# Two-layer macaron block on 8 cores: the first feed-forwards load four row tiles ahead, a tile's transposes move between the halves of its product, and the weights of Q and K are loaded in the projection phase

## The chip, the cores and the metric

The kernel runs on the 8 cores of one Trainium2 chip. Every core computes one of the 8 sequences by itself; the cores exchange nothing. Each core has five engines with a queue of instructions each: TensorE (PE in the profile, its weight loads PEld), VectorE (DVE), ScalarE (ACT), GpSimd (POOL) and SyncE (SP, which only issues DMAs). The metric is the device time of the slowest core in microseconds (us).

## The reference, cut to what matters

x is [8, 4096, 1024] float32, one [4096, 1024] slice for each core. Layer 0 is feed-forward, attention, feed-forward, and both feed-forwards are the same function with the same weights:

```
x = x + 0.5 * _L0_ffn_ref(_layernorm(x), W1, b1, W2, b2, scale)
x = x + _L0_attn_ref(_layernorm(x), c_attn_w, c_attn_b, c_proj_w, c_proj_b)
x = x + 0.5 * _L0_ffn_ref(_layernorm(x), W1, b1, W2, b2, scale)
...
def _L0_ffn_ref(x, W1, b1, W2, b2, scale):
    lt = x[:, 1:17, :]                       # 16 tokens of the sequence
    even, odd = lt[:, ::2, :], lt[:, 1::2, :]
    m1 = (even[:, :4, :, None] * odd[:, :4, None, :]).reshape(Bx, Hx, Dx)
    m2 = (even[:, 4:, :, None] * odd[:, 4:, None, :]).reshape(Bx, Dx, Hx)
    h = gelu(einsum('bsd,hd->bsh', x, W1) + scale * einsum('bsd,bhd->bsh', x, m1) + b1)
    return einsum('bsh,oh->bso', h, W2) + scale * einsum('bsh,boh->bso', h, m2) + b2
```

The attention (Q, K, V with rotary embedding, causal softmax, output projection) and layer 1 (two spectral feed-forwards around a Mamba2 block) are not touched.

## The kernel before

The program is a row of phases with a barrier of all engines between them: the first feed-forward (class `Ffn0`, tag `f0a`), the projections (`phase_qkv`), the softmax (`phase_softmax`), the second feed-forward (`Ffn0`, tag `f0b`), then the spectral, convolution and state-space phases of layer 1. Inside a phase every engine runs its own list in the order of the code, and semaphores (`Sig`; a `wait_ge` waits for a count) tie the lists together. There is no scheduler: the order of the code is the order on the engine.

**A feed-forward.** The 4096 rows are 32 tiles of 128 rows, four tiles to a block, 8 blocks. A row tile t is loaded (`RowNorm.load`, SP), its mean and variance are taken (`stats`, DVE), its reciprocal root (`root`, three small operations on POOL), it is normalized to bf16 into one of two `xn` slots (`normal`, ACT), transposed by eight TensorE operations into a PSUM bank (`turn`), and copied to the transposed block `xlt` (`copy`, DVE). The block's hidden layer takes 256 matmuls (line L554) with a gelu on ACT (L609) after every eight. The second product (L583; L565 in block 0) goes tile by tile, two halves of 32 matmuls each, in banks 4 and 5; DVE adds each half to the residual in `xr` (L687), after POOL has added the bias (L448). During block b the four tiles of block b+1 are normalized, turned and copied: one turn behind each tile of the second product. The next block's first product waits for the copy of its last tile.

**The start of a feed-forward.** W1 and W2 are folded with m1 and m2 on the way in: 64 chunks of 512 KB (`weights(n)`), 32 of W1, then 32 of W2, go through eight staging places, and DVE folds each one (L654, L668). For the fold the even tokens have to be spread over all partitions (`sel`, eight matmuls L529, `even_copy` on ACT and DVE), the odd tokens picked as columns (`oc`), and the 16 token rows of tile 0 stored once to `eo_hbm`, from where the later half is read back. In the kernel before that store (L476) reads the `xn` slot of tile 0, and ACT normalizes tile 2 into that slot only once the store has landed. Tiles 2 and 3 are loaded into the same two `xin` slots as tiles 0 and 1, after these are normalized, and behind six of the weight chunks in SP's queue. The fold of a chunk frees its staging place: from chunk 8 on, `weights(n)` waits for fold n-4.

**The end of the first feed-forward.** When the last hidden layer is done, POOL issues from within its list the loads of the projections' weights into the room of W1 (`load_projections`): V's in eight parts, the output projection's, and Q's and K's (`wqkt`, 1024 x 2048, float32 in memory and bf16 in SBUF). The projections begin with a fold of V's weights into the output projection's (L845, 128 matmuls), between whose groups the first four tiles are turned; then a bias product (L853), and only then the first product that reads Q's and K's weights (L871).

Of the kernel before, what the change touches and what calls it, by code (L numbers as in the profile page):

```python
# [353 lines left out]
class Ffn0:  # L354
# [3 lines left out]
    def __init__(self, g, tag, src, dst, w1, late=None):  # L358
# [15 lines left out]
        self.sel = self.w2[:, 27 * 1024:27 * 1024 + 512]  # L374
        self.xl1 = self.w2[:, 28 * 1024:32 * 1024]
        self.small = [dma_sig(g, tag + f"_small{i}", 1) for i in range(2)]
        self.staged = [dma_sig(g, tag + f"_staged{i}", 15) for i in range(4)]
# [16 lines left out]
        self.r_bias = Sig(g, tag + "_res_bias", 32)  # L394
        self.r_out = [dma_sig(g, tag + f"_res_store{i}", 16) for i in range(2)]

    def chunk(self, n):
# [30 lines left out]
    def gpsimd(self, h):  # L428
        h.tensor_copy(self.sel.rearrange("p (v w) -> p v w", v=4),
                      self.g.sb["idb"][:, 1:9:2].unsqueeze(2).broadcast_to([128, 4, 128])  # L430
                      ).then_inc(*self.sel_made.inc)
        for t in range(8):
            self.ln.root(h, t)
# [19 lines left out]
    def sync(self, h):  # L453
# [14 lines left out]
        ln.load(h, 0)  # L468
        ln.load(h, 1)
        h.dma_start(out=self.b1[:, :], in_=dr["b1_pp"]).then_inc(*self.small[0].inc)  # L470
        h.dma_start(out=self.sc[:, :], in_=dr["scale_pp"]).then_inc(*self.small[1].inc)
        for n in range(6):
            weights(n)
        ln.load(h, 2)
        ln.load(h, 3)
        h.dma_start(out=dr["eo_hbm"], in_=ln.xn[1:17, 0:1024]).then_inc(*self.eo_out.inc)  # L476
        for n in range(6, 64):
            weights(n)
# [41 lines left out]
    def tensor(self, h):  # L520
# [13 lines left out]
        for b in range(8):  # L534
# [38 lines left out]
            for i in range(4):  # L573
                for half in range(2):
# [12 lines left out]
                    mm.then_inc(*self.o_mm.inc)  # L587
                if b < 7:
                    if b == 1 and i == 0:
                        h.wait_ge(*self.o_add(3, 1))  # L590
                    ln.turn(h, b * 4 + 4 + i, 6 + i % 2)

    def scalar(self, h):
# [5 lines left out]
        h.wait_ge(*self.e_mm(7))  # L599
        h.wait_ge(*self.eo_out(0))  # L600
        ln.normal(h, 2)
# [16 lines left out]
    def vector(self, h):  # L618
# [8 lines left out]

        ln.stats(h, 0)
        ln.stats(h, 1)
        copy(0)  # L630
# [7 lines left out]
        copy(1)  # L638
        ln.stats(h, 2)
        ln.stats(h, 3)  # L640
        h.wait_ge(*self.oc_done(0))
# [32 lines left out]
        for b in range(8):  # L674
# [3 lines left out]
            for i in range(4):  # L678
# [6 lines left out]
                for half in range(2):  # L685
# [4 lines left out]
                        op0=ALU.mult, op1=ALU.add).then_inc(*self.o_add.inc)  # L690
                if 0 < b < 7:
                    copy(t + 4)

# [23 lines left out]
def load_projections(g, late):  # L717


    wqk, wvs, wpj = late  # L720

    def load(h, to):
        for m in range(8):
            h.dma_start(out=to[:, 16384 + m * 1024:17408 + m * 1024].rearrange(
                            "p (k w) -> p k w", k=8),
                        in_=g.dr["wv"].rearrange("(k p) d -> p k d", p=128)
                        [:, :, m * 128:(m + 1) * 128]).then_inc(*wvs.inc)
        h.dma_start(out=to[:, 24576:32768].rearrange("p (k d) -> p k d", k=8),
                    in_=g.dr["wprojt"].rearrange("(k p) d -> p k d", p=128)).then_inc(*wpj.inc)
        h.dma_start(out=to[:, 0:16384].rearrange("p (k d) -> p k d", k=8),  # L730
                    in_=g.dr["wqkt"].rearrange("(k p) d -> p k d", p=128)).then_inc(*wqk.inc)
    return load


def phase_qkv(g, kt, low, wload, src):
# [13 lines left out]

    small = [dma_sig(g, f"qkv_small{i}", 1) for i in range(3)]  # L750
    bvb_done = Sig(g, "qkv_bvb_done", 8)
    f_mm = Sig(g, "qkv_fold_mm", 8, 2)
# [12 lines left out]
    with nc.Block() as block:  # L765
        @block.gpsimd
        def _(h):
            for t in range(4):
                ln.root(h, t)
# [1822 lines left out]
def build_program():  # L2592
    nc = bass.Bass("TRN2", target_bir_lowering=False, dynamic_dma_scratch_size=16384)
    with ExitStack() as es:
# [4 lines left out]
        x0, xa, xb = g.dr["x0"], g.dr["xa_hbm"], g.dr["xb_hbm"]  # L2599
        wload = [g.keep(dma_sig(g, f"projection_load{i}", n)) for i, n in enumerate((1, 8, 1))]  # L2600
        with g.room():
# [48 lines left out]
```

## Time and profile before

| | |
|---|---|
| time of the runs shown | median 4756.15 us of 3 (4595.47 to 4781.61) |
| profiled execution, its own time | 4600.18 us |
| its span, slowest core (core 3) | 4598.6 us; cores 4573.5 to 4598.6 |
| granted clock of TensorE, core 3 | 0.972 of full speed |
| busy: PE, DVE, ACT, POOL | 4236.6, 1762.0, 1500.2, 1385.4 us |
| first feed-forward (0 to 967 us) | PE busy 913.93 us |
| second feed-forward (1914 to 2871 us) | PE busy 911.87 us |

A line of a timeline is: start in us, length in us, engine, line of the kernel, operation, tile written and tiles read, shape, xcount of instructions merged into the line; in brackets the idle time of the engine just ahead of the line and what released it. A line of the waits is: engine, tile and line that waited, what released it, us in total, times, longest. A DMA issue is: tile written and read, issuing queue, count, KB, median us from issue to landing. The profiled execution is that of core 3, the slowest.

### The profile page before, as it was taken

What the parts mean: (1) busy time and instruction counts of PE and PEld (TensorE: products, weight loads), DVE (VectorE), ACT (ScalarE), POOL (GpSimd) and SP (SyncE); (2) the same over time, 40 slices, a digit from 0 to 9 for tenths busy, and PEclk for the clock granted to TensorE, in tenths of its full rate; (3) what the DMA queues carried; (4) which work ended last, traced back from release to release, by engine and by line L of the source; (5) the groups of instructions that cost most, each with busy time, mean ns of one, the idle gap of its engine ahead of it and who ended that gap; (6) DMA issues with size and microseconds to landing.
All of it is one profiled execution on the core that took longest, in us unless ns stands there. A gap on an engine that the chain in (4) does not pass through costs nothing. (4 is left out here: it accounts for less than half of the span.)

```text
span 4598.6 us, 69091 instructions; the slowest of 8 cores (4573.5 to 4598.6 us)
## 1 busy us (share of the span) xinstructions
PE 4236.6 (92%) x24076; PEld 2103.3 (46%) x24076; DVE 1762.0 (38%) x3210; ACT 1500.2 (33%) x2289; POOL 1385.4 (30%) x1307
## 2 busy tenths in 40 slices
PE   6999999989997999799999999899989967888888
PEld 2444444434443444344444444444456644444444
DVE  5411111016554454471111110344245545666664
ACT  3222222212321222222222221444334445555554
POOL 1111111115452332012111111433100027777785
PEclk8999999999998999899999999999999978999999
DMA  7611111173326532282111112733222153222221
GB/s 220 188 57 58 57 59 55 42 135 117 114 99 197 186 133 80 80 287 89 55 55 55 56 55 97 177 117 136 83 69 65 47 161 109 81 94 90 81 95 60
DMA packets 175517, 470.35 MB, mean 102 GB/s; under 512 B 34480, under 2 KB 59056, under 8 KB 174544
## 3 DMA queue, kind: packets, MB, share of 16 engines
q1 hardware_dynamic: 149056, 430.01, 27.9%
q0 software_dynamic: 26128, 35.93, 4.2%
q8 instruction: 205, 3.36, 0.3%
q14 instruction: 128, 1.05, 0.1%
HBM read 342.76 MB, written 140.18 MB: 105 GB/s over the span
## 5 line engine op out<-in xcount | busy, mean ns | idle before, releaser
L554 PE MATMUL p<-sb_f0a_xlt,sb_low 128*128 128x512 bf16 x2048 | 450.6, 382 | 20.0 <-DVE sb_low L654 11.4
L554 PE MATMUL p<-sb_f0b_xlt,sb_mamba_xlt 128*128 128x512 bf16 x2048 | 449.9, 381 | 16.0 <-DVE sb_f0b_xlt L625 8.5
L583 PE MATMUL p<-sb_f0a_w,sb_f0a_ht 128*128 128x512 bf16 x1792 | 390.8, 379 | 3.8 <-DVE sb_f0a_xr L687 3.8
L583 PE MATMUL p<-sb_f0b_w,sb_f0b_ht 128*128 128x512 bf16 x1792 | 390.8, 379 | 3.0 <-DVE sb_f0b_xr L687 3.0
L609 ACT ACTIVATE sb_f0a_ht<-p,sb_f0a_b 128x512 bf16<-128x512 f32 x256 | 175.9, 687 | 522.6 <-PE p L554 522.6
L609 ACT ACTIVATE sb_f0b_ht<-p,sb_f0b_b 128x512 bf16<-128x512 f32 x256 | 176.0, 687 | 514.8 <-PE p L554 514.8
L554 PEld LDWEIGHTS p<-sb_f0a_xlt,sb_low 128*128 128x128 bf16 x2048 | 200.4, 98 | 266.3 <-issue 31.6
L554 PEld LDWEIGHTS p<-sb_f0b_xlt,sb_mamba_xlt 128*128 128x128 bf16 x2048 | 200.4, 98 | 261.4 <-issue 25.7
L583 PEld LDWEIGHTS p<-sb_f0a_w,sb_f0a_ht 128*128 128x128 bf16 x1792 | 174.5, 98 | 211.6 <-issue 4.5
L583 PEld LDWEIGHTS p<-sb_f0b_w,sb_f0b_ht 128*128 128x128 bf16 x1792 | 174.4, 98 | 211.0 <-issue 3.7
L1125 PE MATMUL p<-sb_kt,sb_sm_q 128*128 128x512 bf16 (+3 forms) x1152 | 243.3, 369 | 19.3 <-DMA sb_sm_q<-q_hbm 19.3
L1159 PE MATMUL p<-sb_low,sb_sm_pt 128*128 128x512 bf16 x1056 | 245.1, 381 | 3.2 <-DVE sb_sm_pt L1220 3.2
L1411 PE MATMUL p<-sb_sp_wz,sb_mamba_xlt 128*128 128x512 bf16 x1024 | 233.7, 388 | 12.0 <-DVE sb_mamba_xlt L1523 12.0
L1649 PE MATMUL p<-sb_mamba_wx,sb_mamba_xlt 128*128 128x512 bf16 x1024 | 241.1, 379 | 0.1
L871 PE MATMUL p<-sb_qkv_xlt,sb_low 128*128 128x512 bf16 x1024 | 223.7, 379 | 13.6 <-ACT sb_qkv_xlt L894 9.9
L2201 PE MATMUL p<-sb_sd_wo,sb_sd_gt 128*128 128x512 bf16 x1024 | 232.3, 380 | 0.0
L960 DVE SCALAR_TENSOR_TENSOR sb_qkv_tmp<-p,sb_qkv_bqk,sb_qkv_cs 128x512 f32<-128x512 f32 x256 | 173.7, 744 | 132.8 <-PE p L871 132.1
L1185 ACT ACTIVATE sb_sm_p<-p,sb_sm_st 128x512 bf16<-128x512 f32 (+2 forms) x144 | 92.2, 649 | 357.3 <-DVE sb_sm_st L1213 357.3
L687 DVE SCALAR_TENSOR_TENSOR sb_f0b_xr<-p,sb_f0b_xr 128x512 f32<-128x512 f32 x64 | 43.2, 690 | 371.1 <-PE p L583 335.6
L687 DVE SCALAR_TENSOR_TENSOR sb_f0a_xr<-p,sb_f0a_xr 128x512 f32<-128x512 f32 x64 | 43.4, 690 | 369.6 <-PE p L583 319.4
L312 DVE BATCH_NORM_STATS2 sb_f0a_ln_st<-sb_f0a_ln_xin 128x6 f32<-128x512 f32 x64 | 41.0, 683 | 347.4 <-DMA sb_f0a_ln_xin<-x 347.4
L2235 PE MATMUL p<-sb_sd_wm,sb_sd_xl 128*128 128x512 bf16 x512 | 122.3, 383 | 56.0 <-ACT sb_sd_xl L2384 32.0
(281 smaller groups left out, 6728.6 us busy)
## 6 DMA issues: line engine op xcount, KB each, us to landing
sb_sd_xs<-xs_hbm SPq DMA_DIRECT2D x32, 560.0 KB, 4.3
sb_f0a_ln_xin<-x SPq DMA_DIRECT2D x32, 512.0 KB, 6.1
sb_f0a_xr<-x SPq DMA_DIRECT2D x32, 512.0 KB, 5.8
xa_hbm<-sb_f0a_xr SPq DMA_DIRECT2D x32, 512.0 KB, 2.9
sb_qkv_ln_xin<-xa_hbm SPq DMA_DIRECT2D x32, 512.0 KB, 3.5
sb_sm_x<-xa_hbm SPq DMA_DIRECT2D x32, 512.0 KB, 5.6
xb_hbm<-sb_sm_x SPq DMA_DIRECT2D x32, 512.0 KB, 3.2
sb_sm_fold_w<-dft_w SPq DMA_DIRECT2D x32, 512.0 KB, 7.7
```

The lines of the kernel that those rows point to most:

```text
L554: mm = h.matmul(ps[n % 4][:, :], self.w1[:, k * 4096 + ht * 128:k * 4096 + ht * 128 + 128], xl[:, k * 512:(k + 1) * 512], start=(k == 0), ...
L583: mm = h.matmul(ps[4 + half][:, :], self.ht[:, k * 512 + i * 128:k * 512 + i * 128 + 128], self.w2[:, k * 1024 + half * 512:k * 1024 + hal ...
L609: h.activation(out=self.ht[:, ht * 512:(ht + 1) * 512], in_=ps[(b * 32 + ht) % 4][:, :], func=AF.Gelu, bias=self.b1[:, ht:ht + 1]).then_in ...
L871: mm = h.matmul(ps[qk * 2 + part][:, :], wqk[:, k * 2048 + m * 128:k * 2048 + m * 128 + 128], xl[:, k * 512:(k + 1) * 512], start=(k == 0) ...
L960: h.scalar_tensor_tensor(tmp[qk * 4 + j][:, :], src_ps[:, :], bias, cs_, op0=ALU.add, op1=ALU.mult).then_inc(*rot.inc)
L1125: mm = h.matmul(ps[j][:, 0:w], q[:, (tq % 4) * 1024 + c * 128:(tq % 4) * 1024 + c * 128 + 128], kt[:, c * T + a * 128:c * T + e * 128], st ...
L1159: mm = h.matmul(ps[4 + half][:, :], pt[:, c0:c0 + 128], v[:, k * 1024 + half * 512:k * 1024 + half * 512 + 512], start=(k == units[u][1]), ...
L1185: h.activation(out=p[:, c0:c0 + w], in_=ps[j][:, 0:w], func=AF.Exp, bias=col(u, NM), accum_out=col(u, BS + j)).then_inc(*ex.inc)
L1411: mm = h.matmul(ps[2 + n % 3][:, :], xlv[:, k, b, r, :], wzv[:, k, q * 512:q * 512 + 512], start=(k == 0), stop=(k == 7))
L1649: mm = h.matmul(ps[n % 2][:, 0:w], xlv[:, k, b, r, :], wv[i][:, k, :], start=(k == 0), stop=(k == 7))
L2201: mm = h.matmul(ps[3 + 3 * j][:, :], gt[:, (n % 2) * 2048 + c * 128:(n % 2) * 2048 + c * 128 + 128], wo[:, c * 1024 + j * 512:c * 1024 + j ...
L2235: mm = h.matmul(p[:, :], xl[:, c0:c0 + 128], wm[:, c * 1024 + half * 512:c * 1024 + half * 512 + 512], start=(c == 0), stop=(c == 7))
```

## The change

Three things are changed.

(1) At the start of both feed-forwards tiles 2 and 3 get a place of their own, in the room of W2's chunks 20 to 23, and are loaded directly behind tiles 0 and 1, ahead of the weights. The token rows are copied by POOL to a small tile `eo` (in the room of W2's chunk 24), and the store reads that; ACT and SP wait for the copy (`eo_cp`). DVE takes the statistics of all four tiles at the beginning.

(2) In blocks 1 to 6 a tile's turn stands between the two halves of the second product and not behind them, and DVE's copy stands between the two adds.

(3) The load of Q's and K's weights leaves the end of the first feed-forward and is issued by POOL as the first thing in the projections. `load_tables`, the second feed-forward's late load, is as before.

```
+        self.eo = self.w2[0:32, 24 * 1024:25 * 1024]
...
+        self.ln.x_of, self.ln.ready = self.x_of, self.x_ready
...
+    def x_of(self, t):
+        if t in (2, 3):
+            return self.w2[:, (16 + 2 * t) * 1024:(18 + 2 * t) * 1024].bitcast(F32)
+        return self.ln.slot(t)
...
     def gpsimd(self, h):
...
-        for t in range(8):
+        self.ln.root(h, 0)
+        self.ln.root(h, 1)
+        h.wait_ge(*self.ln.normed(0))
+        h.tensor_copy(self.eo, self.ln.xn[0:32, 0:1024]).then_inc(*self.eo_cp.inc)
+        h.wait_ge(*self.eo_cp(0))
+        for t in range(2, 8):
             self.ln.root(h, t)
...
     def sync(self, h):
...
         ln.load(h, 0)
         ln.load(h, 1)
+        h.dma_start(out=self.sc[:, :], in_=dr["scale_pp"]).then_inc(*self.small[1].inc)
+        for t in (2, 3):
+            h.dma_start(out=self.x_of(t), in_=self.src[t * 128:(t + 1) * 128, :]
+                        ).then_inc(*self.x_in[t - 2].inc)
         h.dma_start(out=self.b1[:, :], in_=dr["b1_pp"]).then_inc(*self.small[0].inc)
-        h.dma_start(out=self.sc[:, :], in_=dr["scale_pp"]).then_inc(*self.small[1].inc)
-        for n in range(6):
+        for n in range(8):
             weights(n)
-        ln.load(h, 2)
-        ln.load(h, 3)
-        h.dma_start(out=dr["eo_hbm"], in_=ln.xn[1:17, 0:1024]).then_inc(*self.eo_out.inc)
-        for n in range(6, 64):
+        h.wait_ge(*self.eo_cp(0))
+        h.dma_start(out=dr["eo_hbm"], in_=self.eo[1:17, :]).then_inc(*self.eo_out.inc)
+        for n in range(8, 64):
             weights(n)
...
     def tensor(self, h):
...
                     mm.then_inc(*self.o_mm.inc)
-                if b < 7:
-                    if b == 1 and i == 0:
-                        h.wait_ge(*self.o_add(3, 1))
-                    ln.turn(h, b * 4 + 4 + i, 6 + i % 2)
+                    if b < 7 and half == 0:
+                        if b == 1 and i == 0:
+                            h.wait_ge(*self.o_add(3, 1))
+                        ln.turn(h, b * 4 + 4 + i, 6 + i % 2)
...
     def scalar(self, h):
...
-        h.wait_ge(*self.eo_out(0))
+        h.wait_ge(*self.eo_cp(0))
         ln.normal(h, 2)
...
     def vector(self, h):
...
-                if 0 < b < 7:
-                    copy(t + 4)
+                    if 0 < b < 7 and half == 0:
+                        copy(t + 4)
...
 def load_projections(g, late):
...
-        h.dma_start(out=to[:, 0:16384].rearrange("p (k d) -> p k d", k=8),
-                    in_=g.dr["wqkt"].rearrange("(k p) d -> p k d", p=128)).then_inc(*wqk.inc)
...
 def phase_qkv(g, kt, low, wload, src):
...
         @block.gpsimd
         def _(h):
+            h.dma_start(out=wqk.rearrange("p (k d) -> p k d", k=8),
+                        in_=dr["wqkt"].rearrange("(k p) d -> p k d", p=128)).then_inc(*wload[0].inc)
             for t in range(4):
                 ln.root(h, t)
```

DVE's list at the start of the first feed-forward before (`sb_f0a_ht`, `sb_f0a_xr` and half of `sb_f0a_xlt` are the staging places of the weights, `sb_low` is W1, `sb_f0a_erow` the spread even tokens):

```order
L625 COPY sb_f0a_xlt<-p 128x8x128
L633 TENSOR_SCALAR sb_f0a_oc<-sb_f0a_xlt,sb_f0a_scale 128x64
L426 CAST sb_f0a_erow<-p 128x512 x4
L625 COPY sb_f0a_xlt<-p 128x8x128
L312 BN_STATS sb_f0a_ln_st<-sb_f0a_ln_xin 128x6 x2
L315 BN_AGGR sb_f0a_ln_mv<-sb_f0a_ln_st 128x2
L312 BN_STATS sb_f0a_ln_st<-sb_f0a_ln_xin 128x6 x2
L315 BN_AGGR sb_f0a_ln_mv<-sb_f0a_ln_st 128x2
L654 SCALAR_TENSOR_TENSOR sb_low<-sb_f0a_erow,sb_f0a_oc,sb_f0a_ht 128x1024
L625 COPY sb_f0a_xlt<-p 128x8x128
L654 SCALAR_TENSOR_TENSOR sb_low<-sb_f0a_erow,sb_f0a_oc,sb_f0a_ht 128x1024
L625 COPY sb_f0a_xlt<-p 128x8x128
```

The same stretch now, from the statistics of tile 2 on (`sb_f0a_w` is the room of W2, where tiles 2 and 3 lie):

```order
L312 BN_STATS sb_f0a_ln_st<-sb_f0a_w 128x6 x2
L315 BN_AGGR sb_f0a_ln_mv<-sb_f0a_ln_st 128x2
L312 BN_STATS sb_f0a_ln_st<-sb_f0a_w 128x6 x2
L315 BN_AGGR sb_f0a_ln_mv<-sb_f0a_ln_st 128x2
L647 COPY sb_f0a_xlt<-p 128x8x128
L655 TENSOR_SCALAR sb_f0a_oc<-sb_f0a_xlt,sb_f0a_scale 128x64
L441 CAST sb_f0a_erow<-p 128x512 x4
L647 COPY sb_f0a_xlt<-p 128x8x128
L674 SCALAR_TENSOR_TENSOR sb_low<-sb_f0a_erow,sb_f0a_oc,sb_f0a_ht 128x1024
L647 COPY sb_f0a_xlt<-p 128x8x128
L674 SCALAR_TENSOR_TENSOR sb_low<-sb_f0a_erow,sb_f0a_oc,sb_f0a_ht 128x1024
L647 COPY sb_f0a_xlt<-p 128x8x128
```

The statistics of tiles 2 and 3 have moved from behind the second copy to ahead of the first.

TensorE's list at the end of block 1 before, from the third tile's product (L583) to the next block's first product (L554):

```order
L583 MATMUL p<-sb_f0a_w,sb_f0a_ht 128x512 x64
L346 MATMUL p<-sb_idb,sb_f0a_ln_xn 128x128 x8
L583 MATMUL p<-sb_f0a_w,sb_f0a_ht 128x512 x64
L346 MATMUL p<-sb_idb,sb_f0a_ln_xn 128x128 x8
L554 MATMUL p<-sb_f0a_xlt,sb_low 128x512 x256
```

The same place now:

```order
L605 MATMUL p<-sb_f0a_w,sb_f0a_ht 128x512 x64
L346 MATMUL p<-sb_idb,sb_f0a_ln_xn 128x128 x8
L605 MATMUL p<-sb_f0a_w,sb_f0a_ht 128x512 x64
L346 MATMUL p<-sb_idb,sb_f0a_ln_xn 128x128 x8
L605 MATMUL p<-sb_f0a_w,sb_f0a_ht 128x512 x32
L576 MATMUL p<-sb_f0a_xlt,sb_low 128x512 x256
```

The last turn of a block (L346) now has 32 matmuls between it and the next block's first product; before there was none.

POOL's list at the end of the first feed-forward before (the `BRANCH` rows are the end of one phase and the start of the next):

```order
L724 DMA sb_low<-wv 128x8x128 x8
L728 DMA sb_low<-wprojt 128x8x1024
L730 DMA sb_low<-wqkt 128x8x2048
L448 TENSOR_TENSOR sb_f0a_xr<-sb_f0a_xr,sb_f0a_erow 128x1024 x2
L695 UNCONDITIONAL_BRANCH
L155 ISA
L766 UNCONDITIONAL_BRANCH
L322 TENSOR_SCALAR sb_qkv_ln_mv<-sb_qkv_ln_mv 128x1
```

The same place now:

```order
L744 DMA sb_low<-wv 128x8x128 x8
L748 DMA sb_low<-wprojt 128x8x1024
L468 TENSOR_TENSOR sb_f0a_xr<-sb_f0a_xr,sb_f0a_erow 128x1024 x2
L715 UNCONDITIONAL_BRANCH
L155 ISA
L785 UNCONDITIONAL_BRANCH
L787 DMA sb_low<-wqkt 128x8x2048
L322 TENSOR_SCALAR sb_qkv_ln_mv<-sb_qkv_ln_mv 128x1
```

The load of `wqkt` has moved past the last two bias adds and the phase's end, to ahead of the first root of the projections.

## Rows read from the trace of the kernel before

**Rows 1.** Waits of TensorE, 200 to 960 us (first feed-forward, blocks 1 to 7).
```profile
PE p L554 <- DVE sb_f0a_xlt L625: 7.2, 6, 1.2
```
**Rows 2.** Waits of TensorE, 2100 to 2872 us (second feed-forward).
```profile
PE p L554 <- DVE sb_f0b_xlt L625: 7.3, 6, 1.2
```
**Rows 3.** Timeline of TensorE, end of block 1 of the first feed-forward.
```profile
269.23 0.61 PE L346 MATMUL p<-sb_idb,sb_f0a_ln_xn 128*128 128x128 bf16 x8
269.68 13.98 PE L583 MATMUL p<-sb_f0a_w,sb_f0a_ht 128*128 128x512 bf16 x64
283.49 0.61 PE L346 MATMUL p<-sb_idb,sb_f0a_ln_xn 128*128 128x128 bf16 x8
285.30 15.05 PE L554 MATMUL p<-sb_f0a_xlt,sb_low 128*128 128x512 bf16 x69 [1.20 <-DVE sb_f0a_xlt L625]
```
**Rows 4.** Timeline of VectorE, first tile of block 1 (both halves added).
```profile
240.32 1.29 DVE L687 SCALAR_TENSOR_TENSOR sb_f0a_xr<-p,sb_f0a_xr 128x512 f32<-128x512 f32 x2 [4.00 <-POOL sb_f0a_xr L448]
```
**Rows 5.** Timeline of ScalarE, tiles 8 and 9 normalized in block 1.
```profile
226.90 2.36 ACT L336 ACTIVATE sb_f0a_ln_xn<-sb_f0a_ln_xin,sb_f0a_ln_rs 128x1024 bf16<-128x1024 f32 x2
```
**Rows 6.** Timeline of VectorE, start of the first feed-forward.
```profile
8.04 1.29 DVE L312 BATCH_NORM_STATS2 sb_f0a_ln_st<-sb_f0a_ln_xin 128x6 f32<-128x512 f32 x2 [8.04 <-DMA sb_f0a_ln_xin<-x]
...
10.55 1.29 DVE L312 BATCH_NORM_STATS2 sb_f0a_ln_st<-sb_f0a_ln_xin 128x6 f32<-128x512 f32 x2 [0.92 <-DMA sb_f0a_ln_xin<-x]
...
15.09 0.69 DVE L625 COPY sb_f0a_xlt<-p 128x1024 bf16<-128x1024 bf16 x1 [2.94 <-PE p L346]
...
19.32 0.69 DVE L625 COPY sb_f0a_xlt<-p 128x1024 bf16<-128x1024 bf16 x1
23.82 1.29 DVE L312 BATCH_NORM_STATS2 sb_f0a_ln_st<-sb_f0a_ln_xin 128x6 f32<-128x512 f32 x2 [3.80 <-DMA sb_f0a_ln_xin<-x]
...
32.56 2.47 DVE L654 SCALAR_TENSOR_TENSOR sb_low<-sb_f0a_erow,sb_f0a_oc,sb_f0a_ht 128x1024 bf16<-128x1024 bf16 x2
```
**Rows 7.** Timeline of GpSimd, start of the first feed-forward.
```profile
3.59 0.61 POOL L429 COPY sb_f0a_w<-sb_idb 128x512 bf16<-128x512 bf16 x1 [0.73 <-POOLq L157]
...
25.58 0.22 POOL L322 TENSOR_SCALAR sb_f0a_ln_mv<-sb_f0a_ln_mv 128x1 f32<-128x1 f32 x1 [11.88 <-DVE sb_f0a_ln_mv L315]
...
57.10 1.10 POOL L322 TENSOR_SCALAR sb_f0a_ln_mv<-sb_f0a_ln_mv 128x1 f32<-128x1 f32 x1 [27.91 <-DVE sb_f0a_ln_mv L315]
```
**Rows 8.** Timeline of ScalarE, tile 2 normalized.
```profile
27.11 1.24 ACT L336 ACTIVATE sb_f0a_ln_xn<-sb_f0a_ln_xin,sb_f0a_ln_rs 128x1024 bf16<-128x1024 f32 x1 [8.44 <-POOL sb_f0a_ln_rs L327]
```
**Rows 9.** Timeline of VectorE, start of the second feed-forward.
```profile
1934.99 0.68 DVE L625 COPY sb_f0b_xlt<-p 128x1024 bf16<-128x1024 bf16 x1
...
1944.94 2.47 DVE L654 SCALAR_TENSOR_TENSOR sb_mamba_xlt<-sb_f0b_erow,sb_f0b_oc,sb_f0b_ht 128x1024 bf16<-128x1024 bf16 x2
```
**Rows 10.** Timeline of all engines, first feed-forward to projections.
```profile
986.31 4.00 PE L845 MATMUL p<-sb_low 128*128 128x512 bf16 x9 [18.34 <-PEq L157]
```
**Rows 11.** Timeline of GpSimd, end of the first feed-forward.
```profile
921.39 0.94 POOL L730 DMA_DIRECT2D sb_low<-wqkt  x1
```
**Rows 12.** DMA issues of that load, with its time to landing.
```profile
sb_low<-wqkt POOLq DMA_DIRECT2D x1, 4096.0 KB, 63.2
```
**Rows 13.** Timeline of all engines, second feed-forward to the spectral phase.
```profile
2875.47 29.47 PE L1435 MATMUL p<-sb_mamba_xlt 128*128 128x512 bf16 x128 [4.79 <-PEq L157]
```
**Rows 14.** Timeline of TensorE in the projections: fourth turn, first product of Q.
```profile
1014.58 0.61 PE L346 MATMUL p<-sb_idb,sb_qkv_ln_xn 128*128 128x128 bf16 x8
...
1023.17 13.97 PE L871 MATMUL p<-sb_qkv_xlt,sb_low 128*128 128x512 bf16 x64 [1.08 <-DVE sb_attn_b L941]
```
**Rows 15.** DMA queues, 969 to 970 us: packets, MB, share of 16 engines.
```profile
q0 software_dynamic: 38, 0.16, 95.4%
```
**Rows 16.** DMA queues, 974 to 975 us (q0 is POOL's, q1 is SP's).
```profile
q0 software_dynamic: 29, 0.12, 84.5%
q1 hardware_dynamic: 28, 0.11, 30.1%
```
**Rows 17.** DMA issues of the first feed-forward's last store (968 to 970 us).
```profile
xa_hbm<-sb_f0a_xr SPq DMA_DIRECT2D x1, 512.0 KB, 10.7
```

More of the change, by code:

```diff
@@ L375, in __init__ @@
         self.xl1 = self.w2[:, 28 * 1024:32 * 1024]
+        self.eo = self.w2[0:32, 24 * 1024:25 * 1024]
+        self.eo_cp = Sig(g, tag + "_eo_copy", 1)
+        self.x_in = [dma_sig(g, tag + f"_x_load_two{i}", 1) for i in range(2)]
+        self.ln.x_of, self.ln.ready = self.x_of, self.x_ready
         self.small = [dma_sig(g, tag + f"_small{i}", 1) for i in range(2)]
@@ L395, in __init__, with x_ready @@
         self.r_out = [dma_sig(g, tag + f"_res_store{i}", 16) for i in range(2)]
+    def x_of(self, t):
+        if t in (2, 3):
+            return self.w2[:, (16 + 2 * t) * 1024:(18 + 2 * t) * 1024].bitcast(F32)
+        return self.ln.slot(t)
+    def x_ready(self, t):
+        if t in (2, 3):
+            return self.x_in[t - 2](0)
+        return self.ln.loaded[t % 2](t // 2 if t < 2 else t // 2 - 1)
     def chunk(self, n):
@@ L626, in copy @@
                           ln.copy_in(t, 6 + t % 2)).then_inc(*ln.copied.inc)
-        ln.stats(h, 0)
-        ln.stats(h, 1)
+        for t in range(4):
+            ln.stats(h, t)
         copy(0)
@@ L638, in vector @@
         copy(1)
-        ln.stats(h, 2)
-        ln.stats(h, 3)
         h.wait_ge(*self.oc_done(0))
@@ L717, in load_projections @@
 def load_projections(g, late):
-    wqk, wvs, wpj = late
+    wvs, wpj = late
     def load(h, to):
@@ L750, in phase_qkv @@
     small = [dma_sig(g, f"qkv_small{i}", 1) for i in range(3)]
+    wload = [dma_sig(g, "qkv_w_load", 1)] + wload
     bvb_done = Sig(g, "qkv_bvb_done", 8)
@@ L2599, in build_program @@
         x0, xa, xb = g.dr["x0"], g.dr["xa_hbm"], g.dr["xb_hbm"]
-        wload = [g.keep(dma_sig(g, f"projection_load{i}", n)) for i, n in enumerate((1, 8, 1))]
+        wload = [g.keep(dma_sig(g, f"projection_load{i}", n)) for i, n in enumerate((8, 1))]
         with g.room():
```

## The prediction

> **What bounds the kernel now.** I read the busy table first: TensorE works for most of the span in both feed-forwards, so only places where it stands still can give time, and the change touches three. The waits of TensorE show the first: six times in each feed-forward it waits 1.2 us for DVE's copy of a block's last transposed tile, 7.2 and 7.3 us in all [rows 1, 2]. The timeline shows how: the turn starts at 283.49, the next block's product at 285.30 [rows 3]. The second is the start of a feed-forward. DVE idles before the statistics of tile 2, which start at 23.82, because that tile was loaded late; POOL's root follows at 25.58, ACT's normalization at 27.11, and DVE reaches the third fold only at 32.56 [rows 6 to 8]. From there folds pace TensorE, since each frees the place for a later weight chunk. The third is the end of the first feed-forward: TensorE stands still for 18.34 us [rows 10]. The load of Q's and K's weights, issued at 921.39, took 63.2 us, so it landed at 984.6; TensorE starts 1.7 us after [rows 10 to 12], and on the other seven cores too the phase begins directly behind that landing. The last store was there earlier: issued in 968 to 970, it took 10.7 us [rows 17]. After the second feed-forward, where the late loads are small and have landed, the same gap is 4.79 us [rows 13]. So the barrier waits for POOL's load although nobody needs it yet.
>
> **The turns.** Removed: at each of 12 block ends, the stretch from the last turn to the next product, 285.30 - 283.49 = 1.81 us. Added: that turn between two halves, where it moves the product behind it by 269.68 - 269.23 = 0.45 us [rows 3]. Net 1.36 us, times 12 = 16.3 us. The copy is covered: half a tile lasts 13.98 / 2 = 7.0 us, and DVE's add and copy take some 0.7 us each. In DVE's list the copy now precedes the second half's add; it waits for a turn that is over by then. What is late next at a block's start is the first tile's add: DVE waits 4.00 us for POOL and starts at 240.32 [rows 4], and TensorE waits for it in the second tile. That time is set by the loads of the next tiles, not by the turn, and I leave it. The bounds: if other waits took over, nothing would be left of the 16.3; if only the 1.2 us waits went, 14.5 remain [rows 1, 2].
>
> **The start of the first feed-forward.** Moved: the loads of tiles 2 and 3 go ahead of eight weight loads, and their statistics to ahead of DVE's first copy. In the trace tile 1 came 10.55 - 8.04 = 2.5 us after tile 0 [rows 6]. At that spacing tile 3 lands at 15.6, its statistics end at 17.2, and the copy at 15.09 starts 2.1 us late; if the tiles come as fast as DVE takes them (1.6 us each, from 12.15), 0.3 us late. I take 1.0, since the small load of the scale still stands among them. The second copy then starts at 20.3 instead of 19.32. From there copy, fold, copy, fold, copy stand in a row, 0.6 + 1.2 + 0.6 + 1.2 + 0.6 = 4.3 us (start to start, half of 2.47 for a fold), and the third fold starts at 24.6. Before: 32.56. Gain 7.9 us, between 6.8 and 8.6. Everything behind (chunk 8 waits for the fold of chunk 4, and so on) is the same chain and shifts with it, TensorE included.
>
> The other edits here cost nothing that I can find. POOL's copy of the token rows is 1,024 columns; 512 took 0.61 us [rows 7], so 1.2 us. Behind it in POOL's list are the roots of tiles 2 to 7. Tile 0 is normalized by about 13.9, so the roots of tiles 2 and 3 (1.3 us each) end near 18, when ACT still spreads the even tokens. SP's new wait for that copy stands before the store and chunk 8, and chunk 8 waits for fold 4 anyway. The weights land later by two tiles. At 2.5 us apart the first would land at 18.1, before its fold at 21, but the eighth at 35.6, 5 us after its turn; the trace's folds of these chunks wait for no load, and I take no loss. That 5 us is the lower end for the gain here.
>
> POOL's small operations can be slower: one took 1.10 us beside DVE's folds and 0.22 beside DVE's statistics [rows 7]. In the new order they stand beside statistics and copies, so I take the fast price. The Trainium skill (SBUF — State Buffer, Terms) says that DVE and GpSimd arbitrate for one port pair that is held for a full instruction, the loser blocking. By that rule alone the six root operations would each lose most of a DVE operation, and each start would gain about 0.8 us less; the row beside the statistics speaks against it, the row beside the folds for it.
>
> **The start of the second feed-forward.** The same with warm loads: no delay of the second copy at 1934.99, plus 4.3 us for the row of five and 0.3 for ACT's normalization and the turn: 1939.6 instead of 1944.94 [rows 9]. Gain 5.3 us, between 4.3 and 5.6.
>
> **The load of Q's and K's weights.** Removed: the barrier's wait. The gap shrinks from 18.34 to 4.79, 13.5 us [rows 10, 13]. Added: POOL's issue (0.94 us [rows 11]) ahead of its roots, hidden, since these wait for tiles. The load itself now runs while the projections load their first tiles, and this costs. Alone it moves 38 packets in a microsecond; beside SP's queue both get 28 to 29 [rows 15, 16], so a tile of 128 packets of SP's takes 4.7 us, and a single one, issued beside this load, lands after 10.7 us [rows 17]. Count from TensorE's start (986.31 before). SP issues the projection bias and tiles 0 and 1 at once: tile 0 would land at +16 if the other load ran from the start, somewhat sooner since it needs some microseconds to begin: +15, and tile 1 4.7 later, +19.7. From a tile's statistics to the end of its normalization takes 27.11 + 1.24 - 23.82 = 4.5 us [rows 6, 8]. Tile 0 is normalized at +19.5; only then tile 2 is issued, lands 10.7 later at +30.2, and tile 3 behind it at +34.9, normalized at +39.4. Then comes the fourth turn. Before, it began at 1014.58 and the first product of Q at 1023.17, 8.6 us later [rows 14]. So that product starts at +48.0; before at +36.9. Cost 11.1 us, net gain 13.5 - 11.1 = 2.4 us. The 1,024 packets of the load are through by about +38, so it is the tiles that are late, not the weights. The bounds: if the tiles are not held up at all, the load's own landing near +38 costs 1 us and 12.5 remain; if they must all wait until it is through (1,024 / 38 = 27 us), tile 0 lands near +34, the same steps with free loads end at +56, and the place loses 5.6 us.
>
> The trace's rows bear both ways on a rule of the Trainium skill (DMA: Bandwidth & Descriptors, Rules for kernel authors): to overlap a DMA with compute, issue it early and wait late. By that rule the old place was the right one and the move only costs the 11.1 us. The trace disagrees for the barrier, which waited for the early load.
>
> **The sum.** 16.3 + 7.9 + 5.3 + 2.4 = 31.9 us. The profiled execution took 4600.18 us (span 4598.6, 1.6 around it): 4600.2 - 31.9 = 4568.3. That execution lies 156 us below the median of the runs shown and 5 above the fastest; sum and range are for executions like it.
>
> **The rivals.**
> The tiles get through: if POOL's load begins late or SP's queue is favoured, the last term is 7 to 12.5 instead of 2.4, and the time 4558 to 4564. For: such a load takes some microseconds to start. Against: one for one in [rows 16].
> The load starves the tiles: the last term is -5.6, 4576. For: POOL's packets take three times the engines' share of SP's [rows 16]. Against the same counts.
> The change doesn't do what it says at the barrier: something else holds the gap at 18.34, and the 11.1 us come on top: 4600.2 - 29.5 + 11.1 = 4582. Against: the gap of 4.79 after the second feed-forward. The skill's rule above would end here.
> The turns give nothing, because the first tile's add [rows 4] or another wait takes their place: 4600.2 - 15.6 = 4585.
> Slower than before: the turn inside the block's first tile waits for the normalization of the next block's first tile, and TensorE stands still in mid tile. That normalization begins at 226.90 and takes 1.2 us [rows 5]; the turn comes 7.0 us into the second product, which starts not more than 0.8 us before 226.90, so it has 5 us of slack. Each microsecond beyond costs 12. It decides where it eats the 31.9 us: 31.9 / 12 + 5 = 7.7 us late. At 9 us: 4600.2 - 31.9 + 48 = 4616. Against: nothing in the change delays that normalization.
>
> **How the numbers follow.** The forecast has 0.50, the tiles getting through 0.18, starving 0.12, no smaller gap 0.05, turns without gain 0.08, slower 0.04, and 0.03 for what I haven't thought of. The range: the most (8.6 + 5.6 + 16.3 + 12.5 = 43) gives 4557, the least with the turns intact (about 4 + 4.3 + 14.5 - 5.6 = 17) gives 4583, and 4585 is the case without turns; executions of one kernel differ by 5 us here (4595.5, 4600.2) and a new one may by twice that. So 4547 to 4595. Two per cent, 92 us, is about what a measurement of this kernel can tell from no change. No case comes near it on the fast side, and only the last could on the slow side: faster 0.01, same 0.97, slower 0.02.
>
> **What would show it.** Right: no wait of L576 for the copy of `xlt` in blocks 2 to 7; the third fold near 24.6 and 5 us earlier in the second feed-forward; a gap near 5 us ahead of the projections, and the first product of Q some 48 us behind their start, with TensorE waiting at the turns for ACT. Wrong: folds 3 to 7 waiting for weight loads; a gap still near 18 us; the first product of Q waiting for its weights and not for the tiles.

## The result and the profile after

After took 4563.57 us (median of six; 4554.99 to 4830.59), before 4675.81 us in the same comparison. The ratio of the comparable executions is 0.9931, 95% interval 0.9910 to 0.9952: of 4600.2 us that is 31.7 us (22 to 41), a gain, but under the 2% that counts as a difference here. Two of the three times of before that were shown (4756.15 and 4781.61) are over 3% longer than the fastest, and in every execution of before that long whose cores are on record at least half of the chip had a lower clock; such halves (mean granted clock of the four cores under 0.957) are left out everywhere below. After's profiled execution took 4559.74 us, span 4558.2.

TensorE's waits of after, 190 to 949 us, and of the second feed-forward:
```profile
PE p L605 <- DVE sb_f0a_xr L707: 3.5, 5, 1.9
...
PE p L605 <- DVE sb_f0b_xr L707: 0.5, 1, 0.5
```
The waits for the transposed tile [rows 1, 2] are gone; the waits for VectorE's sums in `xr` are no new ones (before had 3.8 and 3.0 us of them in these stretches). TensorE's timeline of after at the end of block 1:
```profile
266.61 0.61 PE L346 MATMUL p<-sb_idb,sb_f0a_ln_xn 128*128 128x128 bf16 x8
267.06 7.07 PE L605 MATMUL p<-sb_f0a_w,sb_f0a_ht 128*128 128x512 bf16 x31
273.96 2.32 PE L576 MATMUL p<-sb_f0a_xlt,sb_low 128*128 128x512 bf16 x10
```
The turn stands between the halves, and the next block's product follows the second half without a pause [rows 3].

VectorE's timeline of after, starts of the two feed-forwards (tile 2's statistics, the second copy, the third fold; then the second copy and the third fold):
```profile
13.85 1.29 DVE L312 BATCH_NORM_STATS2 sb_f0a_ln_st<-sb_f0a_w 128x6 f32<-128x512 f32 x2 [2.15 <-DMA sb_f0a_w<-x]
...
20.19 0.68 DVE L647 COPY sb_f0a_xlt<-p 128x1024 bf16<-128x1024 bf16 x1
...
24.37 2.48 DVE L674 SCALAR_TENSOR_TENSOR sb_low<-sb_f0a_erow,sb_f0a_oc,sb_f0a_ht 128x1024 bf16<-128x1024 bf16 x2
...
1913.58 0.69 DVE L647 COPY sb_f0b_xlt<-p 128x1024 bf16<-128x1024 bf16 x1 [0.16 <-PE p L346]
...
1917.77 2.47 DVE L674 SCALAR_TENSOR_TENSOR sb_mamba_xlt<-sb_f0b_erow,sb_f0b_oc,sb_f0b_ht 128x1024 bf16<-128x1024 bf16 x2
```
The third fold moved from 32.56 [rows 6] to 24.37 (24.86 on core 3, the core of the rows); 24.6 was forecast. The folds 3 to 8 wait for no weight load, so that sign of being wrong did not come. From the second copy to the third fold it now takes 4.2 us in both, where it took 13.2 and 10.0 [rows 6, 9].

TensorE's timeline of after, first feed-forward to the first product of Q:
```profile
955.12 2.72 PE L866 MATMUL p<-sb_low 128*128 128x512 bf16 x6 [5.29 <-PEq L157]
...
974.15 0.61 PE L346 MATMUL p<-sb_idb,sb_qkv_ln_xn 128*128 128x128 bf16 x8 [3.46 <-ACT sb_qkv_ln_xn L336]
...
990.25 1.01 PE L346 MATMUL p<-sb_idb,sb_qkv_ln_xn 128*128 128x128 bf16 x8 [6.45 <-ACT sb_qkv_xlt L915]
...
1005.48 2.75 PE L892 MATMUL p<-sb_qkv_xlt,sb_low 128*128 128x512 bf16 x12 [1.05 <-DVE sb_attn_b L962]
```
DMA issues of after, 954 to 957 us (KB each, us to landing):
```profile
sb_low<-wqkt POOLq DMA_DIRECT2D x1, 4096.0 KB, 39.1
sb_qkv_ln_xin<-xa_hbm SPq DMA_DIRECT2D x2, 512.0 KB, 15.3
```
The gap fell from 18.34 [rows 10] to 5.29 us. TensorE then waits at the turns for tiles that land late, and the first product of Q stands 50.4 us behind the projections' start, where it stood 36.9 us behind it [rows 10, 14]. Means over the eight cores of the two traces: gap 16.6 to 5.5, first product of Q at +36.9 to +47.8, so the place as a whole gained 0.2 us. Also in the mean, the start of the first feed-forward (to block 1) gained 10.5 us, that of the second 7.8, and blocks 1 to 7 gained 10.0 and 9.3.

### The profile page after: what moved, and what is told of

It is laid out like the page before. It is cut to its first block and busy times, and to the rows that moved or that the text cites. A ratio compares the mean times of both kernels' runs of the same rounds, so it can differ in the third digit from the quotient of the medians.

```text
span 4558.2 us, 68646 instructions; the slowest of 8 cores (4535.2 to 4558.2 us)
## 1 busy us (share of the span) xinstructions
PE 4199.4 (92%) x23627; PEld 2102.3 (46%) x24076; DVE 1761.6 (39%) x3210; ACT 1498.8 (33%) x2289; POOL 1387.2 (30%) x1309
## 3 DMA queue, kind: packets, MB, share of 16 engines
q14 instruction: 128, 1.05, 0.1%
## 5 line engine op out<-in xcount | busy, mean ns | idle before, releaser
L576 PE MATMUL p<-sb_f0b_xlt,sb_mamba_xlt 128*128 128x512 bf16 x2006 | 445.6, 380 | 13.2 <-DVE sb_mamba_xlt L674 8.5
L576 PEld LDWEIGHTS p<-sb_f0b_xlt,sb_mamba_xlt 128*128 128x128 bf16 x2048 | 200.5, 98 | 255.3 <-issue 17.5
L1146 PE MATMUL p<-sb_kt,sb_sm_q 128*128 128x512 bf16 (+2 forms) x1129 | 239.0, 368 | 19.6 <-DMA sb_sm_q<-q_hbm 18.5
L1432 PE MATMUL p<-sb_sp_wz,sb_mamba_xlt 128*128 128x512 bf16 x1001 | 228.9, 384 | 13.5 <-DVE sb_mamba_xlt L1544 12.1
L1146 PEld LDWEIGHTS p<-sb_kt,sb_sm_q 128*128 128x128 bf16 x1152 | 110.2, 99 | 134.3 <-issue 24.1
```

The lines of the kernel that those rows point to most:

```text
L576: mm = h.matmul(ps[n % 4][:, :], self.w1[:, k * 4096 + ht * 128:k * 4096 + ht * 128 + 128], xl[:, k * 512:(k + 1) * 512], start=(k == 0), ...
L1146: mm = h.matmul(ps[j][:, 0:w], q[:, (tq % 4) * 1024 + c * 128:(tq % 4) * 1024 + c * 128 + 128], kt[:, c * T + a * 128:c * T + e * 128], st ...
L1432: mm = h.matmul(ps[2 + n % 3][:, :], xlv[:, k, b, r, :], wzv[:, k, q * 512:q * 512 + 512], start=(k == 0), stop=(k == 7))
```

## Experiments

Chips differ and single executions scatter, so beside the ratios I use the spans of the pairs of cores (0 and 1, 2 and 3, and so on) in undisturbed halves. In each kernel most pairs lie close together; some lie 17 us or more above the mean of the rest, in most kernels at a mean granted clock lower by 0.006 to 0.009. The first kind is called usual pairs below, the second lower pairs. The table has the mean span of the usual pairs in us (standard error 0.7 to 1.9 us), and how many of all pairs were lower ones. Comparison 1 is that of the result; 2 to 5 are the experiments in the order of this section, each on one chip (3 and 4 on the same one), with before beside them.

| kernel | comparison 1 | 2 | 3 | 4 | 5 |
|---|---|---|---|---|---|
| before | | 4585.3, 0/22 | 4585.0, 21/78 | 4587.7, 13/46 | 4587.2, 2/74 |
| after | 4547.3, 0/20 | | 4548.2, 5/12 | 4548.5, 20/32 | 4550.4, 17/40 |
| turns | | 4568.5, 1/16 | | | |
| starts | | 4565.1, 2/18 | | | |
| load | | 4584.3, 1/24 | | | |
| half load | | 4545.4, 5/22 | | | |
| TensorE's turns alone | | | 4590.8, 12/44 | | |
| tiles first | | | 4547.7, 14/30 | | |
| both | | | 4538.5, 12/30 | 4537.5, 7/14 | |
| no load | | | | | 4549.0, 6/34 |
| one pause | | | | | 4553.0, 7/34 |

After is 36.8, 39.2 and 36.8 us shorter than before beside it in comparisons 3 to 5.

**The parts alone** (each is before with one part of the diff; for turns, starts, load and the half load no ratio is on record).

Turns: the last two hunks of `tensor` and `vector`.

> The kernel before with the second part alone (turns and their copies between the halves of a tile's product). From the trace of after, blocks 1 to 7 of the two feed-forwards took 10.0 and 9.3 us less than before in the mean over the cores. Theory: all of that is the turns', so this kernel is about 19 us (0.42%) faster than before, TensorE has no idle time ahead of a turn that waits for a copy, and the starts and the gap ahead of the projections (mean 16.6 us) stay. First rival: the sum on record was right at 16.3 us, and the other 3 us come from the starts. Second rival: the turns only move TensorE's wait to another place (the copy of the next tile), 0 to 5 us.

Measured: 16.8 us less than before. From one block's first product to the next's, blocks 1 to 6 took 112.75 and 112.50 us in the mean in the two feed-forwards, in before 114.22 and 113.97: 1.47 us each, times 12 is 17.6. Block 7, which has no turn, took 110.67 in both. The sum's 16.3 was about right, and the theory's 19 too much: part of what blocks 1 to 7 gained in after comes with the starts (below).

TensorE's turns alone:
```
-                if b < 7:
+                    if b < 7 and half == 0:
                         ln.turn(h, b * 4 + 4 + i, 6 + i % 2)
 (vector: copy(t + 4) stays behind both halves)
```

> The kernel before with TensorE's turns alone between the halves; VectorE's copies stay where they were, behind the second half's sum. Theory: the wait ahead of the next block is for the last tile's copy, and this copy still stands behind the sum that waits for the second half's last product: TensorE waits about as long at a block's start as before (7.2 us in 6 waits), and the kernel gains 0 to 5 us of the 16 to 18 of the turns with their copies. Rival: the turn's place on TensorE is what counts, and VectorE's copy follows soon enough: 14 us or more.

Ratio 1.0003 (0.9973 to 1.0032). Its waits of TensorE, 200 to 966 us:
```profile
PE p L554 <- DVE sb_f0a_xlt L625: 9.9, 6, 1.7
```
Longer than in before [rows 1], and a block takes 114.36 and 114.29 us; the usual pairs are 5.8 us longer than those of before. So the rival falls. The whole gain hangs on the copy's place in VectorE's list: behind the second half's sum it can't start before TensorE has finished.

Starts: the hunks of `x_of`, `x_ready`, `gpsimd`, `sync`, the statistics.

> The kernel before with the first part alone (four tiles loaded at once at the start of both feed-forwards). Theory: the starts are worth what they showed beside the other parts, 10.5 us in the first feed-forward and about 7.3 us in the second, together about 18 us (0.39%); first product of H at the same place as in after. Rival: the sum on record, 13.2 us. Second rival: tiles that are loaded early only make the first weights land later, so that the third fold is not earlier, under 3 us.

Measured: 20.2 us less by the spans. In its trace block 1 starts 8.3 us earlier, the second feed-forward's start is 6.8 us shorter, and the blocks give 2.4, for which I have no cause: 17.5 in all. Both are nearer to the theory's 18 than to the 13.2 on record. The first product of H stands at a mean of 24.4 us, as in after (24.3).

Load: the hunks of `load_projections` and `phase_qkv`.

> The kernel before with the third part alone (the load of Q's and K's weights issued at the start of the projections). Theory: the phase's end waits for the load that GpSimd issued, so the gap ahead of the projections falls from a mean of 16.6 to about 5.5 us; but the load then shares the DMA engines with the four x tiles, and the first product of Q comes 48 us after the projections' start where it came 37 us after it: net 0 to 2 us, no change that can be measured. First rival: the tiles are not what Q waits for, Q stays at +37 to +40, gain 9 to 13 us. Second rival: the phase's end waits for the last store of x and not for the load: the gap stays at 16 to 18 us and the kernel is about 11 us slower.

Measured: 1.0 us less, which is nothing. TensorE's timeline, core 0:
```profile
968.69 15.31 PE L846 MATMUL p<-sb_low 128*128 128x512 bf16 x62 [4.81 <-PEq L157]
987.32 0.61 PE L346 MATMUL p<-sb_idb,sb_qkv_ln_xn 128*128 128x128 bf16 x8 [3.32 <-ACT sb_qkv_ln_xn L336]
...
1003.01 1.01 PE L346 MATMUL p<-sb_idb,sb_qkv_ln_xn 128*128 128x128 bf16 x8 [6.04 <-ACT sb_qkv_xlt L895]
...
1018.43 1.89 PE L872 MATMUL p<-sb_qkv_xlt,sb_low 128*128 128x512 bf16 x8 [1.08 <-DVE sb_attn_b L942]
```
The gap is 4.8 us on every core that can be read, and the first product of Q stands at +47.7 in the mean of the undisturbed cores. Both rivals fall: the phase's end does wait for the load, and the tiles do pay for it. The load held the phase's end in two ways. In the five kernels that have all of it there (before, turns, starts, TensorE's turns alone, no load) the last store of x took 9.0 to 11.6 us to land, in the others 2.6 to 3.3; and behind the landed store the load itself took another 0.3 to 6.9 us.

**Half the load at either place.**
```
 load_projections:  + dma_start(to[:, 0:8192], wqkt[0:512])      # k = 0 to 3, phase's end
 phase_qkv, gpsimd: + dma_start(wqk[:, 8192:16384], wqkt[512:])  # k = 4 to 7
```

> The kernel after with the load of Q's and K's weights cut in two: the rows of k = 0 to 3 are loaded at the end of the first feed-forward, as before, and those of k = 4 to 7 at the start of the projections. Theory: half a load lands at about 970 us on the time axis of before (984.6 less half of 28 us), 2 us after TensorE's last product, so the gap stays near 5.5 us, and the other half (14 us of the DMA engines) holds up the tiles half as long: the first product of Q at +38 to +43 us, so 5 to 10 us better than after, ratio to before about 0.991. Rival: any load there at the phase's end makes the wait (gap 10 us or more), or the tiles are late for another reason (Q at +48): the same as after, 0.993.

Gap 5.5 us: the early half landed at 940 to 951 us, 3 to 8 us before SP's first instruction of the projections. In the four kernels with the whole load there that have all cores undisturbed (before, starts, TensorE's turns alone, no load: 32 cores) SP starts 1.33 to 1.43 us behind that landing. The first product of Q came at +43.2 in the mean (40.2 to 46.8), 4.6 us earlier than in after. By the span the kernel is 39.9 us shorter than before, where after was 36.8 to 39.2: such a small difference the spans can't show.

**Tiles first.**
```
+ x_of(2), x_of(3): in qst[1]; SP loads all four tiles without a wait
  gpsimd: + h.wait_ge(*ln.ready(3))   # then wqkt, whole
```

> The kernel after with the projections' four tiles loaded first as in the run with both, and the whole load of Q's and K's weights issued by GpSimd when tile 3 has landed. Theory: the folds are not held up any more, and the wait moves to the load itself: it is issued at about +13 us and takes 27 to 29 us alone, so the first product of Q comes at +41 to +44 us, waiting for the load, 4 to 6 us better than after. Rival: the order makes no difference, since the same 6 MB go through the same DMA engines before Q: Q at +47 to +48 as in after.

Ratio 0.9929 (0.9898 to 0.9960). TensorE's timeline, core 1, from the gap on:
```profile
949.59 15.61 PE L875 MATMUL p<-sb_low 128*128 128x512 bf16 x64 [5.55 <-PEq L157]
965.03 0.61 PE L346 MATMUL p<-sb_idb,sb_qkv_ln_xn 128*128 128x128 bf16 x8
...
991.37 4.00 PE L901 MATMUL p<-sb_qkv_xlt,sb_low 128*128 128x512 bf16 x9 [7.12 <-DMA sb_low<-wqkt]
```
No turn waits here any more (of the 32 turns on eight cores one waits, 1.1 us); the wait is now for the weights themselves, issued at 960.56 and landed 30.3 us later. That core has Q at +41.8, but the mean is +44.8, between theory and rival, and the usual span is after's.

**Both**: the half load, issued by GpSimd when tile 3 has landed.

> The kernel after with the load of Q's and K's weights cut in two as in the half-load run, and with the projections' tiles 2 and 3 loaded into a store buffer of Q that is free at that time, so that SP's four loads wait for nothing, while GpSimd issues its half only when tile 3 has landed. Theory: the four tiles then have the DMA engines to themselves (2 MB, on the ground by +12 to +15 us), the half load lands by +30 us, nothing holds TensorE's folds, and the first product of Q comes at +36 to +38 us with the gap at 5.5 us: 10 us better than after, ratio to before about 0.991. Rival: the tiles' rate does not depend on GpSimd's load but on the other cores' loads at the same time, Q stays at +43 (the mean of the half-load run) or later.

Ratio 0.9937 (0.9901 to 0.9973), but usual pairs 4538.5, 10 us under after's 4548.2 beside it, and 12 of 30 pairs lower ones. The first product of Q came at +35.6 and +37.0 on two cores and at +41.2 to +42.3 on the others. It was run once more, as it turned out on the same chip.

> The kernel with the half load and the tiles first, on another chip. Theory: TensorE's folds run without a wait, the first product of Q comes at +36 us where the granted clock stays at 1.0, and the kernel is 10 us better than after on the same chip (ratio to before 0.990 to 0.992). Rival: the folds without pauses lower TensorE's granted clock in the projections (0.81 was seen on six of eight cores in the first profile of this kernel), Q comes at +42 us on most cores again, and the time is within 4 us of after's.

Again 4537.5 against 4548.5, and 7 of the 14 pairs were lower ones. Core 7 of this run, TensorE's timeline:
```profile
944.85 15.27 PE L878 MATMUL p<-sb_low 128*128 128x512 bf16 x64 [5.42 <-PEq L157]
959.95 0.61 PE L346 MATMUL p<-sb_idb,sb_qkv_ln_xn 128*128 128x128 bf16 x8
...
980.22 5.12 PE L905 MATMUL p<-sb_qkv_xlt,sb_low 128*128 128x512 bf16 x23 [1.05 <-DVE sb_attn_b L975]
```
Between the gap and Q TensorE waits only the 1.05 us for VectorE that after has too, and Q comes at +35.4. On cores 0 to 5 it came at +41.6 to +44.0, though no turn waited more than 1.5 us there: their matmuls were slower. Windows of core 0 (TensorE busy, weight load, VectorE, ScalarE, GpSimd, then the granted clock, the DMA share and GB/s):
```profile
920.00:950.00 30.00, 29.94 (x139) 13.38 (x137) 2.77 (x4) 0.00 (x0) 4.69 (x2) 1.00 1.03 191
955.00:990.00 35.00, 34.79 (x154) 15.59 (x155) 7.13 (x20) 16.25 (x22) 5.07 (x13) 0.80 0.80 181
1010.00:1110.00 100.00, 97.26 (x419) 42.60 (x418) 47.95 (x77) 26.44 (x32) 43.87 (x52) 0.81 0.34 104
1120.00:1140.00 20.00, 20.00 (x90) 8.83 (x89) 17.66 (x29) 2.87 (x3) 16.06 (x18) 0.94 0.26 79
1200.00:1300.00 100.00, 96.38 (x493) 45.05 (x491) 60.25 (x97) 25.90 (x32) 52.98 (x60) 1.00 0.39 115
```
Up to the gap TensorE worked without a break at 1.00, the level of 2.4 GHz. Behind it the clock was 0.50, the level of 1.2 GHz, from 956 to 959 us, 1.00 from 960 to 964, and from 965 us on 0.81, between the two levels. It came back within the window of 1120 to 1140 us on cores 0, 1 and 2 alike; its mean of 0.94 puts that at about 1126 us. After showed 0.81 beside it too.

> The kernel after once more, beside the three others on the same chip: ratio to before 0.993 (0.991 to 0.995 on record), first product of Q at +47 to +50 us.

> The kernel after beside it on the same chip: ratio to before 0.993, the first product of Q at +47 to +50 us, granted clock in the projections at 1.0 on the cores of an undisturbed die.

Ratio of the latter 0.9964 (0.9922 to 1.0006). Against the expectation, two and six of their eight cores had 0.81 or 0.82 from 20 to 120 us behind the first product of Q, and from that product to the second feed-forward these cores took 914 to 926 us, the others 898 to 905.

**Which comes first, the pause or the clock?** No load is after without its third part.

> The kernel after without its third part (four tiles at the starts, turns between the halves; Q's and K's weights loaded at the end of the first feed-forward as before). In the profiles of after, of the tiles-first run and of both runs with half the load, pairs of cores showed a granted clock of 0.81 from the projections' start on, for over 100 us, which costs such a pair some 20 us; in the profiles of kernels whose TensorE pauses 13 to 20 us ahead of the projections all cores were at 1.00 from 16 us after the start. Theory: the short pause (5.5 us) is what goes before the lower clock, so here every core is at 1.00 in the projections, pairs at the usual clock span 4547 to 4551 us as in after (the load's place nets nothing), and fewer pairs fall to the lower clock than in after on the same chip (about 1 in 4 as in before, where after had 1 in 2). Rival: the lower clock comes and goes with the chip whatever the kernel does there: as many such pairs as in after.

One pause is both, with one line more in TensorE's program, ahead of its first fold:
```
+ h.wait_ge(*ln.ready(3))
```

> The kernel with the half load and the tiles first, in which TensorE's first fold of the projections waits until tile 3 has landed: one pause of about 18 us in place of 5.5 us. The first product of Q then comes at +49 us, counted from the end of the gap of 5.5 us, as late as in after. Theory of the pause: all cores at 1.00 in the projections, pairs at the usual clock as long as in after (4547 us), few pairs at the lower clock. Rival: the load's traffic or the chip makes the lower clock, and half of the pairs show 0.81 in the projections in spite of the pause.

> The kernel after beside the two on the same chip, for the share of pairs of cores at the lower clock in the projections: about half if it is the chip of the last two comparisons, and none of eight cores if it is like the chip of the first.

Ratios 0.9924 (0.9868 to 0.9979), 0.9953 (0.9912 to 0.9994), and 0.9953 (0.9910 to 0.9997) for after. One pause, core 0, the same windows around its folds and Q:
```profile
913.00:943.00 30.00, 29.84 (x137) 13.58 (x139) 2.77 (x4) 0.00 (x0) 3.24 (x2) 1.00 1.04 192
965.00:1000.00 35.00, 34.20 (x169) 16.21 (x174) 3.84 (x14) 18.14 (x25) 5.04 (x13) 0.92 0.49 99
1010.00:1110.00 100.00, 95.56 (x480) 44.66 (x488) 63.56 (x103) 27.26 (x33) 56.43 (x64) 1.00 0.37 113
```
TensorE paused 17.3 us; the clock was 0.92 over the folds (0.92 to 0.95 on the eight cores, up to Q) and 1.00 behind them, on all eight. The usual pairs took 4553.0 us, 2.6 more than after beside it and 15 more than both on the other chip (4538.5 and 4537.5), so it is a probe and no gain.

Counted in the undisturbed cores of all profiled executions, 0.81 or 0.82 in that stretch: 0 of 44 where the pause was 12 to 20 us (before, turns, starts, TensorE's turns alone, no load, one pause), 28 of 68 where it was 5 to 6 us (after, load, half load, tiles first, both). The chip has a part in it. With the short pause it was 0 of 20 cores in comparisons 1 and 2, 26 of 40 in 3 and 4, and 2 of 8 in 5; where the lower clock came at all, that is 28 of 48 against 0 of 24 with the long pause. On the last chip 17 of 40 pairs of after were lower ones, 6 and 7 of 34 with the long pause. One pause and both differ in TensorE's wait alone, but they ran on different chips, and lower pairs exist in before too, in places that no profile here caught. So the short pause is shown as what goes before the lower clock in the projections on these two chips, not as its only cause.

The traces show one condition more. The two cores of a pair were always alike: of the 34 undisturbed pairs with the short pause 14 had the lower clock, on both cores. They are all among the 21 pairs whose two cores began the projections within 1.6 us of each other (each counted from its own first instruction); of the 13 pairs that began 2.4 us or more apart none had it. With the long pause 9 pairs began within 1.6 us, and none had it. No run here moved one core of a pair against the other, so this stays a pattern.

By ratio no version is told apart from after: both is 10 us better on usual pairs, no load has fewer lower ones.

## Why the prediction was right or wrong

**Two steps failed.** The first is the one that set the sum against the profiled execution and offered the result as the time: 4568 beside the shown median of 4756.15 is 4.0% less, where 0.69% was measured. The text saw the 156 us between them, said that the sum was for executions like the profiled one, and gave no change that holds for the others. The second is a term of the sum that was mis-sized, the starts of the two feed-forwards: 13.2 us in the sum, 20.2 by spans and 17.5 by trace. The range held the time, and the sum of 31.9 us met the 31.7 of the ratio (22 to 41), but that is partly luck: by the spans of the usual pairs after is 36.8 to 39.2 us shorter than before, and the three parts alone add up to 38.0. Term by term:

- *The turns*, 16.3 us: 16.8 by spans and 17.6 by blocks in the turns alone. Right, and with the mechanism named (the copy is covered by the second half), which TensorE's turns alone confirms. The first tile's add did not take the wait's place, and the first tile's turn waited for nothing, so that rival for a slower kernel had no part.
- *The starts*, 7.9 + 5.3 = 13.2 us: 20.2 by spans, 17.5 by the trace of starts. The mechanism was right (third fold at 24.37; GpSimd's first operation of a root took the 0.22 us that the sum counted on), the size was read from one core. The first product of H moved from a mean of 33.4 to 24.3 us over the cores, 9.1, but on core 3 only from 33.0 to 25.3. From the first spread matmul of the second feed-forward to its first product of H core 3 took 14.5 us, the least of the eight (mean 15.9); after, the mean is 8.9. What the blocks (2.4 by the trace) and the spans add to that has no cause here.
- *The load*, 2.4 us: 0.2 by the means of the traces, 1.0 in load alone, and after is 1.4 longer than no load; by the spans' errors (1 to 1.5 us each) the place gained nothing. Cost 11.1 forecast, 10.9 measured, first product at +48.0 forecast, +47.8 measured; the tiles landed at +14.0, +19.3, +29.5 and +33.9 us on core 6 (+9.8, +15.6, +26.6 and +31.4 on core 0) where +15, +19.7, +30.2 and +34.9 were forecast. But the gap's 13.5 came from core 3, whose gap of 18.34 was the widest (mean 16.6, so 11.1). The rivals "the tiles get through", "the load starves the tiles" and "no smaller gap" all fell.
- *Missing*: the lower clock behind the short pause. It costs a core about 20 us, was there on 28 of the 48 cores profiled with the short pause on two chips, and the time is that of the slowest core. There the third part may be a loss: over all pairs of comparison 5 no load took 4554.5 us and after 4562.4, but their ratios (0.9924 and 0.9953) don't tell them apart. No step of the prediction looked at what the 18 us pause did for TensorE.

The rule of the Trainium skill that the prediction weighed (DMA: Bandwidth & Descriptors, Rules for kernel authors: issue early, wait late) neither holds nor falls here. The early place costs the phase's end 11.1 us, the late place costs the tiles 10.9. With half of the load at each place the phase's end paid nothing (gap 5.5 us) and the tiles 6.3 (first product of Q at +43.2); a load in the projections cost nothing only when it was half and had the tiles ahead of it (first product of Q at +35.4 to +37.0 on the four cores at full clock, +36.9 in before).

## What to carry to other kernels

A wait is removed by moving the step that ends it in every list it stands in: the turn without the copy gave nothing. Moving a load away from a phase's end gains nothing where the first loads of the next phase then share the DMA engines with it; cutting it in two and putting the tiles first was worth 10 us on pairs at the usual clock, though not by the ratio. Read each term on all cores, not on the slowest one, and give a forecast as a change against executions whose clocks agree.

## What the hardware showed that I had not expected

Shortening a pause of TensorE can cost clock. With 5 to 6 us of pause ahead of dense matmuls, pairs of cores on two of the chips ran at a granted clock of 0.81 for some 160 us (965 to about 1126 on core 0 above); with 12 to 20 us none did. The Trainium skill (TensorE: Matmul & The Clock Gate, Part 1) tells of a third state at 13/16 of the clock, set by a peak-current limit for a whole die. 0.81 agrees with the level; here it came to pairs of cores (in three profiles of after 0 and 1 low, 2 and 3 at 1.00 in the same half), not to a half of the chip.

The phase's end waits for GpSimd's load although no instruction of the phase does: SP's next instruction followed its landing by 1.33 to 1.43 us on all 32 cores looked at, over landings between 953.5 and 985.1 us.
